# Adjacency matrices of a graph by one-hot matmuls: sums kept in PSUM per bucket, groups of 128 edges, all marks by VectorE

### Which function is being tuned?

```python
neigh_sum = jax.ops.segment_sum(x[edge_src], edge_dst, num_segments=n)          # layer 0
neigh_mean = neigh_sum / jnp.maximum(deg, 1.0)[:, None]
...
deg = jax.ops.segment_sum(w, dst_f, num_segments=n)                             # layer 1, w with self loops
dinv = jnp.where(deg > 0, jax.lax.rsqrt(deg), 0.0)
norm = dinv[src_f] * w * dinv[dst_f]
agg = jax.ops.segment_sum(h[src_f] * norm[:, None], dst_f, num_segments=n) + b_conv
```

### What does the change do?

A group is now one block of 128 edges; there are 352. VectorE makes all four marks of a group, the two weighted ones in one operation each (compare, then multiply by a part of the weight). A bucket's sums stay in one of four PSUM slots of two banks; TensorE takes the slot from a register, into which four 6-bit bucket numbers are loaded at a time. All matmuls have start=False; ScalarE clears each slot beforehand and copies it to the matrices once when the bucket's last group is done. GpSimd adds the self loops. As the matrices are written by copies and no longer added to, their clearing at the end of the stage before is gone.

```diff
--- before.py
+++ after.py
 BUCKET = 32
 NB = -(-NODES // BUCKET)
-GROUP = 384
+GROUP = P
 NG = (EDGES + NB * (GROUP - 1)) // GROUP
-NG += NG % 2
-CHUNKS = GROUP // P
-THIRD = 171, 9
-assert all(n * THIRD[0] >> THIRD[1] == n // CHUNKS for n in range(EDGES // P + CHUNKS + 1))
-SLOTS_PER_P = NG * CHUNKS
-FIRST = 8
+NG += -NG % 4
+SLOTS_PER_P = NG
+FIRST = 32
+FIELDS = 4
+PARTS = 2
 ONE_HOT = T * BUCKET
+RING = 4
+QUAD, DIGIT = 4, 6
...
-            pool.wait_ge(s["f_out"], T + 1)
-            nc.gpsimd.memset(v_[:, T - 1, :], 0.0).then_inc(s["cleared"], 1)
-            pool.wait_ge(s["cleared"], 1)
...
-            def clear(part):
-                n = part.shape[1] // D
-                nc.scalar.copy(part.rearrange("p (n d) -> p n d", n=n),
-                               positions.zeros[:].unsqueeze(1).broadcast_to([P, n, D])).then_inc(s["act_cleared"], 1)
...
-    BUFS = 4
+    BUFS = 8
     with ExitStack() as stack:
         m = Memory(nc, stack, "ad_")
-        edges = m.sb("edges", [P, SLOTS_PER_P, 4])
-        to = m.sb("to", [P, BUFS, CHUNKS, ONE_HOT], F32R)
-        row, row_high, row_low = (m.sb(n, [P, BUFS, CHUNKS, P], F32R) for n in ("row", "row_high", "row_low"))
-        ps = m.psum("ps", [P, BUFS, 2, 512])
-        ps_w, ps_c = ps[:, :, 0, :], ps[:, :, 1, :]
+        edges = m.sb("edges", [P, SLOTS_PER_P, FIELDS])
+        to = m.sb("to", [P, BUFS, ONE_HOT], F32R)
+        row = m.sb("row", [P, BUFS, 1 + PARTS, P], F32R)
+        ps = m.psum("ps", [P, RING, 2, 512])
         totals = arena[:, 0:2 * T * DST].rearrange("p (m b n) -> p m b n", m=2, b=T)
         weights = totals[:, 0]
-        loaded, columns_made, rows_made, scaled, used, added, chain, arrived = (m.sem(n) for n in (
-            "loaded", "columns_made", "rows_made", "scaled", "used", "added", "chain", "arrived"))
+        loaded, made, used, freed, moved, looped, arrived = (m.sem(n) for n in (
+            "loaded", "made", "used", "freed", "moved", "looped", "arrived"))
         block = stack.enter_context(nc.Block(no_gpsimd_drain=True))
-        def pool_rows(t):
-
-            return CHUNKS - t % 2
-
-        def field(t, c, f):
-
-            s = t * CHUNKS + c
-            if isinstance(t, int) and t < FIRST:
-                return g.first_edges[:, s, f:f + 1]
-            return edges[:, s, f:f + 1] if isinstance(s, int) else edges[:, bass.ds(s, 1), f:f + 1].squeeze(1)
+        def field(t, f):
+
+            return g.first_edges[:, t, f:f + 1] if t < FIRST else edges[:, t, f:f + 1]
         @block.sync
         def _(sp):
-            sorted_edges, cut = g.sorted_edges.rearrange("(p s) f -> p s f", p=P), FIRST * CHUNKS
-            sp.dma_start(edges[:, cut:], sorted_edges[:, cut:]).then_inc(loaded, 16)
+            sorted_edges = g.sorted_edges.rearrange("(p s) f -> p s f", p=P)
+            sp.dma_start(edges[:, FIRST:], sorted_edges[:, FIRST:]).then_inc(loaded, 16)
             sp.wait_ge(loaded, 16)
             for cut in ROW_CUTS:
                 sp.dma_start(g.xn[cut], g.neighbour.rearrange("(t p) d -> p t d", p=NT)[cut]).then_inc(arrived, 16)
@@ -1174,96 +1146,69 @@
         @block.gpsimd
         def _(pool):
-            pool.wait_ge(g.first_loaded, 16)
-
-            def build_rows(t, u):
-
-                if t == FIRST:
-                    pool.wait_ge(loaded, 16)
-                pool.wait_ge(used, t + 1)
-                for c in range(pool_rows(t)):
-                    last = nc.gpsimd.tensor_scalar(row[:, u, c, :], g.iota[:, 0:P], field(t, c, 0), None, ALU.is_equal)
-                last.then_inc(rows_made, 1)
-
-            for t in range(NG):
-                build_rows(t, t % BUFS)
+            for b in range(T):
+                pool.wait_ge(moved, ((b + 1) * NT - 1) // BUCKET + 1)
+                own = weights[0:NT, b, b * NT:(b + 1) * NT]
+                nc.gpsimd.tensor_tensor(own, own, g.ident[0:NT, 0:NT], ALU.add).then_inc(looped, 1)
+            pool.wait_ge(looped, T)
         @block.vector
         def _(dve):
             v = nc.vector
             dve.wait_ge(g.first_loaded, 16)
-
-            def add_loops():
-
-                for b in range(T):
-                    own = weights[0:NT, b, b * NT:(b + 1) * NT]
-                    last = v.tensor_tensor(own, own, g.ident[0:NT, 0:NT], ALU.add)
-                last.then_inc(chain, 1)
-
-            def build_columns(t, u):
+            for t in range(NG):
+                u = t % BUFS
                 if t == FIRST:
                     dve.wait_ge(loaded, 16)
-                dve.wait_ge(used, t + 1)
-                for c in range(pool_rows(t), CHUNKS):
-                    v.tensor_scalar(row[:, u, c, :], g.iota[:, 0:P], field(t, c, 0), None, ALU.is_equal)
-                for c in range(CHUNKS):
-                    last = v.tensor_scalar(to[:, u, c, :], g.iota[:], field(t, c, 1), None, ALU.is_equal)
-                last.then_inc(columns_made, 1)
-                if t == 1:
-                    add_loops()
-
-            def add(t, u):
-                at = dve.value_load(g.group_offset[0:1, t:t + 1] if isinstance(t, int)
-                                    else g.group_offset[0:1, bass.ds(t, 1)], min_val=0, max_val=DST - BUCKET)
-                dve.wait_ge(used, t + (BUFS + 1))
-
-                if t == 0:
-                    dve.wait_ge(chain, 1)
-                dve.wait_ge(added, t + BUFS)
-                part = totals[:, :, :, bass.ds(at, BUCKET)]
-                v.tensor_tensor(part, part, ps[:, u, :, 0:ONE_HOT].rearrange("p m (b n) -> p m b n", b=T), ALU.add).then_inc(added, 1)
-
-            in_turn(build_columns, add, NG, BUFS)
-
-            dve.wait_ge(added, NG + BUFS)
+                if t >= BUFS:
+                    dve.wait_ge(used, t - BUFS + 2)
+                v.tensor_scalar(to[:, u, :], g.iota[:], field(t, 1), None, ALU.is_equal)
+                v.tensor_scalar(row[:, u, 0, :], g.iota[:, 0:P], field(t, 0), None, ALU.is_equal)
+                for n in range(PARTS):
+                    last = v.tensor_scalar(row[:, u, 1 + n, :], g.iota[:, 0:P], field(t, 0), field(t, 2 + n), ALU.is_equal, ALU.mult)
+                last.then_inc(made, 1)
         @block.scalar
         def _(act):
-            act.wait_ge(g.first_loaded, 16)
-
-            def scale(t, u):
-                if is_tile(t, FIRST):
-                    act.wait_ge(loaded, 16)
-                act.wait_ge(rows_made, t + 1)
-                act.wait_ge(columns_made, t + 1)
-                for c in range(CHUNKS):
-                    nc.scalar.activation(row_high[:, u, c, :], row[:, u, c, :].bitcast(F32), ACT.Copy, scale=field(t, c, 2))
-                    last = nc.scalar.activation(row_low[:, u, c, :], row[:, u, c, :].bitcast(F32), ACT.Copy, scale=field(t, c, 3))
-                last.then_inc(scaled, 1)
-
-            for t in range(NG):
-                scale(t, t % BUFS)
+            zero = g.iota[:, 0:ONE_HOT].unsqueeze(1).broadcast_to([P, 2, ONE_HOT])
+
+            def clear(slot):
+                nc.scalar.activation(ps[:, slot, :, 0:ONE_HOT], zero, ACT.Copy, scale=0.0).then_inc(freed, 1)
+
+            for b in range(RING):
+                clear((b + 1) % RING)
+            for b in range(NB):
+                if b + 1 < NB:
+                    end = act.value_load(g.bucket_end[0:1, b:b + 1], min_val=1, max_val=NG + 1)
+                    act.wait_ge(used, end)
+                else:
+                    act.wait_ge(used, NG + 1)
+                act.wait_ge(freed, b + 1)
+                nc.scalar.copy(totals[:, :, :, b * BUCKET:(b + 1) * BUCKET],
+                               ps[:, (b + 1) % RING, :, 0:ONE_HOT].rearrange("p m (b n) -> p m b n", b=T)).then_inc(moved, 1)
+                if b + RING < NB:
+                    act.wait_ge(moved, b + 1)
+                    clear((b + 1) % RING)
+            act.wait_ge(moved, NB)
         @block.tensor
         def _(pe):
-            pe.sem_inc(used, BUFS)
-            pe.sem_inc(added, BUFS)
-
-            def product(t, u):
-                pe.wait_ge(columns_made, t + 1)
-
-                pe.wait_ge(added, t + 1)
-                pe.wait_ge(rows_made, t + 1)
-                for c in range(CHUNKS):
-                    pe.matmul(ps_c[:, u, 0:ONE_HOT], row[:, u, c, :], to[:, u, c, :], start=(c == 0), stop=(c == CHUNKS - 1))
-                pe.wait_ge(scaled, t + 1)
-                for c in range(CHUNKS):
-                    pe.matmul(ps_w[:, u, 0:ONE_HOT], row_high[:, u, c, :], to[:, u, c, :], start=(c == 0), stop=False)
-                    last = pe.matmul(ps_w[:, u, 0:ONE_HOT], row_low[:, u, c, :], to[:, u, c, :], start=False,
-                                     stop=(c == CHUNKS - 1))
+            pe.sem_inc(used, 1)
+
+            def product(t, bucket):
+                u, slot = t % BUFS, bucket & (RING - 1)
+                ps_w, ps_c = (ps[:, bass.ds(slot, 1), i, 0:ONE_HOT].squeeze(1) for i in range(2))
+                pe.wait_ge(freed, bucket)
```

(80 more changed lines are left out.)

1 line of the change is left out of this document (removed).

### Where does the old version spend its time?

One profiled execution on the slowest core, in us unless ns is written; L12 is line 12 of the kernel. 1 busy time (PEld: TensorE's weight loads), 2 busy tenths in 40 slices (PEclk: granted clock), 3 DMA queues, 4 the chain that ended last, 5 costly groups with the idle time before them and its releaser, 6 DMA issues. The chain is left out here.

```text
span 1808.8 us, 24235 instructions
## 1 busy us (share of the span) xinstructions
PE 1650.7 (91%) x7691; PEld 1068.4 (59%) x7692; DVE 865.7 (48%) x2084; ACT 574.4 (32%) x1578; POOL 722.6 (40%) x804
## 2 busy tenths in 40 slices
PE   7299898995888888998999987999999999999998
PEld 3044334453777776444444556777677776767765
DVE  8944566465999999886665573000000000000002
ACT  0111101343999997012111251112121221212213
POOL 3777777777999997701111005000000000053005
PEclk9999899998999999999999998999999999999999
DMA  9000471011200001104000419555042400520004
GB/s 262 2 2 2 172 254 30 19 25 26 65 1 1 1 1 41 19 1 163 1 0 1 186 40 313 210 203 203 17 156 103 170 17 17 204 79 18 17 17 125
DMA packets 76137, 143.95 MB, mean 80 GB/s; under 512 B 21797, under 2 KB 23333, under 8 KB 71849
## 3 DMA queue, kind: packets, MB, share of 16 engines
q1 hardware_dynamic: 49415, 118.44, 19.0%
q0 software_dynamic: 18976, 10.95, 2.6%
q10 hardware_dynamic: 7682, 13.87, 2.3%
HBM read 107.61 MB, written 35.56 MB: 79 GB/s over the span
## 5 line engine op out<-in xcount | busy, mean ns | idle before, releaser
L391 POOL DMA_INDIRECT sorted_edges<-fa_records,fa_edge_slot x313 | 315.8, 1009 | 123.7 <-issue 100.5
L2236 PEld LDWEIGHTS et_ps_h<-ex_turned,arena 128*128 128x128 f32 x3072 | 349.1, 193 | 15.9 <-issue 15.9
L2236 PE MATMUL et_ps_h<-ex_turned,arena 128*128 128x128 f32 x3072 | 349.4, 276 | 4.7 <-issue 4.7
L2246 PE MATMUL et_ps_y<-arena,et_hidden_t 128*128 x768 | 337.5, 592 | 0.0
L2151 DVE TENSOR_SCALAR ex_turned<-et_ps_t,ex_ln_g,ex_ln_b 128x128 f32<-128x128 f32 x96 | 32.8, 403 | 582.3 <-PE et_ps_t L2218 582.3
L2246 PEld LDWEIGHTS et_ps_y<-arena,et_hidden_t 128*128 128x128 f32 x768 | 142.2, 190 | 160.7 <-issue 160.7
L1185 POOL TENSOR_SCALAR ad_row<-iota,ad_edges 128x128 fp32r<-128x128 f32 x340 | 229.4, 690 | 16.2 <-PE ad_ps L1262 16.2
L2122 POOL DMA_INDIRECT xn_rows<-slot_out,from_slots x10 | 12.1, 1214 | 475.5 <-POOLq L2119 472.7
L1261 PE MATMUL ad_ps<-ad_to,ad_row_high 128*128 128x320 f32 x432 | 144.4, 345 | 32.4 <-ACT ad_row_low L1241 32.2
L1240 ACT ACTIVATE ad_row_high<-ad_row,ad_edges 128x128 fp32r<-128x128 f32 x408 | 159.1, 390 | 0.0
L1241 ACT ACTIVATE ad_row_low<-ad_row,ad_edges 128x128 fp32r<-128x128 f32 x408 | 158.0, 387 | 0.0
(11 more groups left out here) (439 smaller groups left out, 2052.3 us busy)
## 6 DMA issues: line engine op xcount, KB each, us to landing
arena<-L_ffn_W SPq DMA_DIRECT2D x16, 4096.0 KB, 18.1
slot_rows<-fa_zeros SPq DMA_DIRECT2D x1, 7424.0 KB, 27.4
slot_out<-fa_zeros SPq DMA_DIRECT2D x1, 7168.0 KB, 50.4
slot_out<-et_y ACTq DMA_DIRECT2D x24, 256.0 KB, 2.0
et_rows_in<-slot_rows ACTq DMA_DIRECT2D x24, 256.0 KB, 2.7
sorted_edges<-fa_records,fa_edge_slot POOLq DMA_INDIRECT x313, 2.1
arena<-x SPq DMA_DIRECT2D x1, 2240.0 KB
neighbour<-fa_Wv SPq DMA_DIRECT2D x10, 224.0 KB
```

Source lines behind the costliest of these rows:

```text
L391: nc.gpsimd.indirect_dma_start(g.sorted_edges, bass.IndirectOffsetOnAxis(ap=self.edge_slot[0:rows, e:e + 1], axis=0), self.records[0:rows, ...
L2236: last = pe.matmul(ps_h[:, f % 2, i, :], x.weights[:, at:at + P], turned[:, k, :], start=(k == 0), stop=(k == KD - 1))
L2246: last = pe.matmul(ps_y[:], hidden_t[:, i, :], x.weights[:, bass.ds(buffer * (2 * HALF) + (HALF + i * D), D)], start=(i == 0), stop=(i == ...
```

### How long did it take before?

| | us |
|---|---|
| median of 3 runs | 1811.08 (1808.39 to 1813.56) |
| span of the profiled execution | 1808.8 |
| first column mark of the adjacency stage starts at | 449.25 |
| last addition of the stage starts at | 714.3 |
| PE, DVE, ACT, POOL busy over the whole span | 1650.7, 865.7, 574.4, 722.6 |

### Faster or slower?

New time over old: 1.0503, so slower.

| | before | after |
|---|---|---|
| median, us | 1812.32 (1808.39 to 1813.56, 4 runs) | 1902.95 (1901.5 to 1904.47, 4 runs) |
| span of the profiled execution, us | 1808.8 | 1902.7 |
| first wide mark of the stage starts at | 449.25 | 450.23 |
| first sums over the finished matrices start at | 715.68 | 809.09 |
| from there to the end of the span | 1093.1 | 1093.6 |

The changed kernel is slower, ratio 1.0503 (95% interval 1.0487 to 1.0519), by 90.6 us. The traces place nearly all of it. Between the two profiled executions, whose spans differ by 93.9 us, the stage, from its first mark to the first sums over the matrices, accounts for 92.5: it takes 358.9 us in place of 266.4.

A forecast was written before the change was run, and what follows sets the result against it. VectorE was taken to bound the adjacency stage before and after: 0.96 us per block times 352 = 338 us, against 263, is +75 us, giving 1888 us for the kernel, range 1835 to 1935.

The forecast's parts named there:

- VectorE bounds the stage before and after: Adjacency stage: VectorE busy 258 of 260 us before, TensorE 228; after, VectorE's marks take 338 us against 263.
- What left VectorE is less than what came to it: Adjacency stage: 144 additions (about 105 us) leave VectorE, all edge marks come to it; net +75 us.
- Price of a block 0.96 us: VectorE's four marks per 128 edges: 0.29 + 0.19 + 2 x 0.24 = 0.96 us, times 352 = 338 us.
- GpSimd slowing VectorE, the way to a faster kernel: Adjacency stage: without GpSimd's marks a block falls to 0.67 us, stage 236 us, kernel 1785; faster given 0.10.
- TensorE stays behind VectorE: Adjacency stage: three matmuls at 0.15 us per block, 0.45 and register work, less than VectorE's 0.96.
- The gain that the additions seemed to hold: Adjacency stage: taking the 144 additions of 0.73 us off VectorE removes about 105 us of its work.

### Why was the prediction right?

The main cause: VectorE's four small marks per block of 128 edges take 1.006 us, times 352 blocks = 354 us, and VectorE was busy 355.97 of 356.0 us with them, where the same stage had taken 266 us before. The whole kernel went from 1812.32 to 1902.95 us; the forecast was 1888, +75 us in the stage from a sum of durations.

- **VectorE bounds the stage before and after: right after the change, half right before.** Leaving one weighted mark out of the changed kernel brought 69 us back, and making the rows of four blocks in joint operations, on the same engine, brought 69 us. Before the change ScalarE was as full as VectorE, busy 258.8 of 260 us, which the prediction did not name. It subtracts the measured length of the stage, so this did not touch its sum.
- **What left VectorE is less than what came to it: right.** The 144 additions had a pitch of 0.73 us, 105 us in all. The wide marks gave back about 36 us: 432 at 0.30 to 0.35 before, 352 at 0.29 to 0.30 after. What came: 352 x 0.51 us of weighted rows (180 us) and about 57 us of plain rows (352 x 0.20, less the 72 that VectorE had made before). An estimate from these pitches is 180 + 57 - 105 - 36 = +96 us; the stage grew by 92.5.
- **Price of a block 0.96 us: 5% low.** Plain rows were forecast at 0.19 and took 0.20; the wide marks 0.29, and took 0.29 to 0.30; weighted ones 0.24, and took 0.255. The last was taken from a two-operand operation with a PSUM source (pitch 0.32 us), less 0.06 for the SBUF source, and is the term that was mis-sized: 2 x 0.015 x 352 = 11 us. All four marks together make 0.046 x 352 = 16 us, which is what the forecast of the whole lacked (15 us). A slip of 2 us goes the other way: the stage before is put at 263 us to the last addition, and the times give 714.3 - 449.3 = 265. The Trainium skill, "VectorE: DVE Perf Modes", in its section on the trn2 errata, says of the cost between instructions that "a single large tile pays it once; many small tiles pay it per-tile". The traces agree in direction: three single rows took 0.71 us of VectorE per block, 12 joint rows 1.91 us per four blocks, 0.48 per block, though in another form of operation. By an estimate from the single marks, 192 columns more cost 0.10 us, so of a plain row's 0.20 us about 0.07 is columns and 0.13 is there for each instruction.
- **GpSimd slowing VectorE, the way to a faster kernel: wrong, rightly given a small chance.** With GpSimd idle the plain row kept its 0.274 us and the wide mark fell only from 0.401 to 0.374 (medians), not to the 0.25 from start to start that this way needed. With a useless mark per block added on GpSimd the kernel took 1918.08 us, 15 us more.
- **TensorE stays behind VectorE: right in its conclusion, wrong in its size.** The forecast was 0.45 us of matmuls and register work without a price. With marks always ready TensorE took 0.81 us per block, and 0.44 once the registers were replaced by fixed slots, so register work is 0.37. So it was only 0.2 us per block from being the bound, and it held two kernels that had relieved VectorE at 1831.5 us (weighted rows by ScalarE) and 1833.65 us (rows made in fours). That VectorE stayed the bound is in part luck: at the forecast's 0.96 us the margin was 0.15.
- **The gain that the additions seemed to hold was small.** With them cut almost away in the old kernel the stage ended only 8.6 us earlier, as ScalarE's scalings were full right behind. ScalarE was then left busy 54 of 356 us by the change, and its work was put on the engine that was full.

With the plain and high rows made in fours, the low ones by ScalarE, and fewer waits on TensorE, the kernel with sums kept in PSUM took 1803.55 us, ratio 0.9958 (0.9943 to 0.9973) to the kernel before. Keeping sums in PSUM is not what cost the 90 us; the division of the marks is. The part of the fewer waits in this is argued from three traces, not tested alone.

### What carries over to other kernels?

Before moving work off a full engine, look at which engine is full next, and at what the move puts back: price each operation by its pitch (start to start in a run of its own kind), including the cost of each small instruction, and multiply by the new count. Many 128-column operations on VectorE can be joined over several tiles, which brought 69 us here. Where TensorE addresses come from registers, count its sequencer as an engine of its own: price loads, register arithmetic and the semaphore waits that are instructions of their own, per block.

### What did the runs show of the hardware?

- A register load on TensorE's queue (300 ns, and 151 ns of register operations behind it) delayed the next matmul by about half a microsecond; four in a row stopped it for 2.5 us, and the register arithmetic of each block added 0.2 us to three matmuls of 0.15 (0.65 against 0.44).
- A semaphore wait that was an instruction of its own on TensorE's queue lasted 51 ns. One per block went unseen behind matmuls with fixed addresses (0.44 us per block); with register addresses none, one and two in a block went with about 0.55, 0.65 and 0.76 us (blocks behind no load).
- GpSimd took 0.949 us on average for a compare-and-multiply over 128x128 with two per-partition operands, against 0.69 us for the compare alone, each beside a busy VectorE; where ScalarE marked as well it took 1.133. VectorE paid 0.255 against 0.20 from start to start.
- TensorE's granted clock was 0.83 from 460 to 700 us in the changed kernel, where TensorE stood idle in front of 172 of 352 blocks, and 0.50 (1.2 GHz) in the kernel with one weighted row, where it had two matmuls per 0.80 us. In the kernels in which it was the bound with one load per four blocks it was 1.00 (2.4 GHz), and with four loads in a row 0.85 and 0.88.
- In the kernel with one weighted row a single 125x125 addition on GpSimd was recorded with 21.4 us:

```profile
L1152 POOL TENSOR_TENSOR arena<-arena,ident x10: 403/544/21440, 481.3 to 737.1; 125x125 f32<-125x125 f32 x10
```

The Trainium skill, "SBUF — State Buffer", in the section on its two separate sides, calls the port pair of VectorE and GpSimd an exclusive lock, held for a whole instruction in some of VectorE's modes and forms, on which the loser fully blocks. VectorE was busy all of the 40 us around this row, but none of its marks in that time lasted longer than 0.47 us, and beside a VectorE as full as that GpSimd's useless marks took 0.742 us on average, against 0.69 in the kernel before. So the lock alone does not explain 21.4 us, and the cause is open.
